# Neighbouring images overlapped in embedding and quantising, and one logits stage with the router matrix stationary

**Profile.** One profiled execution on the slowest core, in us unless ns is written; L12 is line 12 of the kernel. 1 busy time (PEld: TensorE's weight loads), 2 busy tenths in 40 slices (PEclk: granted clock), 3 DMA queues, 4 the chain that ended last, 5 costly groups with the idle time before them and its releaser, 6 DMA issues. The chain is left out here.

```text
span 5275.0 us, 94703 instructions
## 1 busy us (share of the span) xinstructions
PE 3491.9 (66%) x26570; PEld 2468.3 (47%) x26571; DVE 3402.5 (65%) x9227; ACT 2500.9 (47%) x5519; POOL 1961.8 (37%) x2715
## 2 busy tenths in 40 slices
PE   6773554555555555545588848889898987740798
PEld 5663332232233223234588824555555546640687
DVE  2322558999999999974499955555555556631354
ACT  0100006666666666631255526666666654411354
POOL 0001006667667766731000004433333435408333
PEclk8776555555555555555699969999999998855899
DMA  2221000000000000030000015555555541113111
GB/s 56 47 49 20 0 0 7 9 10 10 9 10 10 9 10 10 9 91 16 12 0 0 0 49 176 178 172 172 168 173 172 171 148 43 61 33 107 44 48 38
DMA packets 358174, 309.73 MB, mean 59 GB/s; under 512 B 137374, under 2 KB 346963, under 8 KB 358026
## 3 DMA queue, kind: packets, MB, share of 16 engines
q1 hardware_dynamic: 346314, 294.43, 19.0%
q0 software_dynamic: 11712, 13.78, 0.9%
HBM read 146.79 MB, written 162.72 MB: 59 GB/s over the span
## 5 line engine op out<-in xcount | busy, mean ns | idle before, releaser
L588 POOL TENSOR_SCALAR e_bits<-e_bits,c 128x274 int32<-128x274 int32 x384 | 484.9, 1279 | 0.0
L597 POOL TENSOR_SCALAR probs<-e_bits,gfac 128x274 f16<-128x274 f32 x864 | 447.1, 518 | 63.8
L654 PE MATMUL psS<-k,q 16*128 16x274 f16 x768 | 156.6, 404 | 448.2 <-DVE e_bits L851 448.2
L851 DVE SCALAR_TENSOR_TENSOR e_bits<-psS,bias,t 128x274 int32<-128x274 f32 x864 | 394.5, 494 | 0.0
L754 ACT ACTIVATE t<-psS,bias 128x274 int32<-128x274 f32 x864 | 380.3, 486 | 15.6
L837 DVE TENSOR_REDUCE mx<-psS 128x2 f32<-128x548 f32 (+1 forms) x480 | 320.6, 668 | 72.7 <-PE psS L654 71.0
L209 PE MATMUL psO<-tokW,patchT 128*92 128x192 f32 x1152 | 283.5, 425 | 118.9 <-DVE patchT L242 116.7
L751 ACT ACTIVATE bias<-mx,fbias 128x2 f32<-128x2 f32 (+1 forms) x480 | 142.1, 296 | 464.1 <-DVE mx L837 462.1
L2464 PE MATMUL rpsA<-rxs,rw 128*128 128x274 f16 (+1 forms) x1920 | 338.6, 288 | 30.1 <-DVE rxs L2831 14.4
L2856 DVE CUSTOM_DVE_ANT_0 rs<-rpsS,rbias 128x274 f32<-128x274 f32 x576 | 233.3, 438 | 183.6 <-issue 176.0
L2417 POOL TENSOR_TENSOR rnm<-rmx,rminus 128x2 f32<-128x2 f32 (+1 forms) x320 | 62.1, 194 | 730.1 <-DVE rmx L2856 631.7
(11 more groups left out here) (437 smaller groups left out, 8998.4 us busy)
## 6 DMA issues: line engine op xcount, KB each, us to landing
rel_scratch<-rpos SPq DMA_DIRECT2D x256, 401.0 KB, 3.1
rbias<-rel_scratch SPq DMA_DIRECT2D x256, 274.0 KB, 3.2
patches<-in_x SPq DMA_DIRECT2D x448, 42.0 KB
ctx_scratch<-ctxs SPq DMA_DIRECT2D x96, 137.0 KB, 2.0
cin<-ctx_scratch SPq DMA_DIRECT2D x32, 411.0 KB, 3.2
rel_scratch<-rpos SPq DMA_DIRECT2D x64, 200.5 KB, 2.7
sorted_scratch<-g1zero SPq DMA_DIRECT2D x90, 98.0 KB
f2xs<-sorted_scratch SPq DMA_DIRECT2D x45, 196.0 KB, 2.5
```

The lines of the kernel that those rows point to most:

```text
L588: last = nc.gpsimd.tensor_scalar(e[:, p, t, :], e[:, p, t, :], S.c1[:, :], 2.0 ** 23, ALU.mult, ALU.max)
L597: last = nc.gpsimd.tensor_scalar(pr[:, p, t, 0:N], ef[:, p, t, :], g[:, p, t:t + 1], PROB_BIAS, ALU.mult, ALU.add)
L851: last = nc.vector.scalar_tensor_tensor(e[:, p, 2 * j + i, :], psS[:, slot, i, 0:N], b2[:, slot, i:i + 1], t16[:, slot, i, :], ALU.add, AL ...
```

**Starting point.**

- median of 3 executions: 5278.95 us (5276.65 to 5286.36)
- profiled execution: 5276.75 us, span 5275.0 us
- busy: TensorE, VectorE, ScalarE, GpSimd: 66%, 65%, 47%, 37%
- embedding: patch transposes, first and last start: 15.1 and 438.3 us
- embedding, start of one projection to the next, around 260 us: 251.05 to 264.80 us
- quantising: start of one image's transposes to the next: 623.31 to 631.56 us
- first router: token transposes, first and last start: 2417.1 and 2558.3 us
- second router: token transposes, first and last start: 4572.3 and 4710.4 us
- second router: DMAs that clear the scratch: issued 4569.55 us on, for 69.25 us
- granted TensorE clock: embedding (100 to 480 us), quantising, first logits: 0.72 to 0.74, 0.50, 0.50

**Task.**

```python
h = tok(x / 255)                      # 196 patches x 768 @ W[768, 192] + b, class token, positions
h = concat([h, txt], axis=1)          # 32 images x 274 tokens x 192
# attention with integers: LayerNorm, then one scale for all of it
s_x = max(|LN(h)|) / 127; x_int = clip(round(LN(h) / s_x))
qkv_int = x_int @ wq_int.T + round(b_qkv / (s_x * s_wq))
s_qkv = max(|qkv_int * s_x * s_wq|) / 127      # a maximum over all images
h = h + attention(...)
# first mixture: 4 experts, 192 hidden
logits = LN(h) @ router_w + router_b; idx = argmax(softmax(logits)); h = h + (expert idx of LN(h)) + LN(h)
h = h + attention_with_relative_positions_and_gelu_layer(LN(h))
# second mixture: 8 experts, 768 hidden
logits = LN(h) @ Ws + bs; h = h + (expert argmax of LN(h)) * max(softmax(logits))
```

**Change tried.** The loops of embedding and quantising are skewed: TensorE transposes image b + 1 ahead of the matmuls of image b, and the copies out, the quantising on VectorE and the loads follow. The first and last two images are taken out of the loops. Two memsets of `xT` move from the quantising stage to that of the weights. The logits of both routers are computed in a new stage, `router_logits`, two images apart: the router matrix is stationary, the 276 token columns of an image move, ScalarE adds the bias, and 96 small transposes at the end turn the logits back. The choice of the experts stays in `gates` and `route`. The helpers `images`, `has` and `since` stand in each of the three stages; those of the first are shown. Blank lines are left out.

```diff
+        def images(eng, image):
+            for b in range(2):
+                image(b, b)
+            with eng.Fori(1, B // 2 - 1) as i:
+                for p in range(2):
+                    image(i * 2 + p, p)
+            for b in range(B - 2, B):
+                image(b, b % 2)
+        def has(b, ahead):
+            return not isinstance(b, int) or b + ahead < B
+        def since(b, n):
+            return not isinstance(b, int) or b >= n
...
+            def load(b, p):
+                if since(b, 2):
+                    sp.wait_ge(tr_done, reached(b - 1))
+                for r in range(GRID):
+                    g, q = r // 7, r % 7
+                    sp.dma_start(patches[GRID * q:GRID * (q + 1), p, g, :].rearrange("w (r c) -> w r c", r=PATCH),
+                                 xv[bass.ds(b, 1), r, :, :, :].rearrange("b w r c -> (b w) r c")).then_inc(x_in[p], 16)
+            def text(b, p):
+                if since(b, 2):
+                    sp.wait_ge(h_ready, reached(b * 3 - 3))
+                sp.dma_start(add2[T2P:TR, p, :], txt[bass.ds(b, 1), :, :].rearrange("b n c -> (b n) c")).then_inc(txt_in[p], 16)
+            def image(b, p):
+                if has(b, 2):
+                    load(b + 2, p)
+                if has(b, 1):
+                    text(b + 1, 1 - p)
+            load(0, 0)
+            load(1, 1)
+            text(0, 0)
+            images(sp, image)
...
-            with pe.Fori(0, B // 2) as i:
-                for p in range(2):
-                    pe.wait_ge(x_in[p], reached(i * (16 * GRID) + 16 * GRID))
-
-                    pe.wait_ge(pt_act, reached(i * 4 + 2 * p))
-                    pe.wait_ge(pt_dve, reached(i * 4 + 2 * p))
-                    for g in range(2):
-                        for k in range(PD // 128):
-                            last = nc.tensor.transpose(psT[:, 2 * g + k // 3, 98 * (k % 3):98 * (k % 3) + 98],
-                                                       patches[0:98, p, g, 128 * k:128 * (k + 1)], S.ident[0:98, 0:98])
-                    last.then_inc(tr_done, 1)
-
-                    pe.wait_ge(pt_act, reached(i * 4 + 2 * p + 2))
-                    pe.wait_ge(pt_dve, reached(i * 4 + 2 * p + 2))
-                    pe.wait_ge(h_ready, reached(i * 6 + 3 * p))
-                    for t in range(NT):
-                        for k in range(PD // 128):
-                            last = nc.tensor.matmul(psO[0:TR, t, 0:C], patchT[:, p, k, TS * t:TS * t + TR], Wt[:, k, :],
-                                                    start=(k == 0), stop=(k == PD // 128 - 1))
-                    last.then_inc(mm_done, 1)
+            def transposed(b, p):
+                pe.wait_ge(x_in[p], reached(b * (8 * GRID) + (16 - 8 * p) * GRID))
+                if since(b, 1):
+                    pe.wait_ge(pt_act, reached(b * 2))
+                    pe.wait_ge(pt_dve, reached(b * 2))
+                for g in range(2):
+                    for k in range(PD // 128):
+                        last = nc.tensor.transpose(psT[:, 2 * g + k // 3, 98 * (k % 3):98 * (k % 3) + 98],
+                                                   patches[0:98, p, g, 128 * k:128 * (k + 1)], S.ident[0:98, 0:98])
+                last.then_inc(tr_done, 1)
+            def image(b, p):
+                if has(b, 1):
+                    transposed(b + 1, 1 - p)
+                pe.wait_ge(pt_act, reached(b * 2 + 2))
+                pe.wait_ge(pt_dve, reached(b * 2 + 2))
+                if since(b, 1):
+                    pe.wait_ge(h_ready, reached(b * 3))
+                for t in range(NT):
+                    for k in range(PD // 128):
+                        last = nc.tensor.matmul(psO[0:TR, t, 0:C], patchT[:, p, k, TS * t:TS * t + TR], Wt[:, k, :],
+                                                start=(k == 0), stop=(k == PD // 128 - 1))
+                last.then_inc(mm_done, 1)
+            transposed(0, 0)
+            images(pe, image)
...
+            def patches_out(b, p):
+                act.wait_ge(tr_done, reached(b + 1))
+                if since(b, 2):
+                    act.wait_ge(mm_done, reached(b - 1))
+                for j in range(2):
+                    nc.scalar.activation(patchT[:, p, 3 * j:3 * j + 3, 1:99],
+                                         psT[:, j, 0:294].rearrange("p (k n) -> p k n", k=3), ACT.Copy).then_inc(pt_act, 1)
+            def image(b, p):
+                if has(b, 1):
+                    patches_out(b + 1, 1 - p)
+            patches_out(0, 0)
+            images(act, image)
...
+            def patches_out(b, p):
+                dve.wait_ge(tr_done, reached(b + 1))
+                if since(b, 2):
+                    dve.wait_ge(mm_done, reached(b - 1))
+                for j in range(2):
+                    nc.vector.tensor_copy(patchT[:, p, 3 * j:3 * j + 3, 99:197],
+                                          psT[:, 2 + j, 0:294].rearrange("p (k n) -> p k n", k=3)).then_inc(pt_dve, 1)
+            def image(b, p):
+                if has(b, 1):
+                    patches_out(b + 1, 1 - p)
+                dve.wait_ge(mm_done, reached(b + 1))
+                dve.wait_ge(txt_in[p], reached(b * 8 + (16 - 8 * p)))
+                if since(b, 2):
+                    dve.wait_ge(h_kept, reached(b - 1))
+                for t in range(NT):
+                    a = addend[:, t, :] if t < 2 else add2[:, p, :]
+                    nc.vector.scalar_tensor_tensor(rows[:, p, t, :], psO[0:TR, t, 0:C], 1.0 / 255.0,
+                                                   a, ALU.mult, ALU.add).then_inc(h_ready, 1)
...
+            patches_out(0, 0)
+            images(dve, image)
...
+        @block.gpsimd
+        def _(pool):
+            nc.gpsimd.memset(S.xT[CK:KA, :, :], 1.0).then_inc(x_set, 1)
+            nc.gpsimd.memset(S.xT[0:CK, :, B * N:(B + 1) * N], 0.0).then_inc(x_set, 1)
...
-            nc.gpsimd.memset(S.xT[CK:KA, :, :], 1.0).then_inc(memset_ok, 1)
-            nc.gpsimd.memset(S.xT[0:CK, :, B * N:(B + 1) * N], 0.0).then_inc(memset_ok, 1)
...
-            pe.wait_ge(memset_ok, reached(3))
-            with pe.Fori(0, B // 2) as i:
-                for p in range(2):
-                    pe.wait_ge(xq_ready, reached(i * 2 + p + 1))
-                    pe.wait_ge(xt_ready, reached(i * 2 + p))
-                    for k in range(2):
-                        for t in range(NT):
-                            last = nc.tensor.transpose(psX[0:CK, k, TR * t:TR * t + TR], xq[:, p, t, CK * k:CK * k + CK], S.identb[0:TR, 0:TR])
-                    last.then_inc(tr_done, 1)
-                    pe.wait_ge(xt_ready, reached(i * 2 + p + 1))
-                    for ch in range(8):
-                        m = 128 if ch < 6 else CK
-                        if ch % 2 == 0:
-                            pe.wait_ge(z_read, reached(i * 8 + 4 * p + ch // 2))
-                        cols = bass.ds(i * (2 * N) + p * N, N)
-                        nc.tensor.matmul(psZ[0:m, ch % 4, 0:N], S.wT[0:CK, 0, 128 * ch:128 * ch + m], S.xT[0:CK, 0, cols], start=True, stop=False)
-                        nc.tensor.matmul(psZ[0:m, ch % 4, 0:N], S.wT[0:KA, 1, 128 * ch:128 * ch + m], S.xT[0:KA, 1, cols], start=False, stop=True).then_inc(z_ready, 1)
+            pe.wait_ge(memset_ok, reached(1))
+            def transposed(b, p):
+                pe.wait_ge(xq_ready, reached(b + 1))
+                if since(b, 1):
+                    pe.wait_ge(xt_ready, reached(b))
+                for k in range(2):
+                    for t in range(NT):
+                        last = nc.tensor.transpose(psX[0:CK, k, TR * t:TR * t + TR], xq[:, p, t, CK * k:CK * k + CK], S.identb[0:TR, 0:TR])
+                last.then_inc(tr_done, 1)
+            def image(b, p):
+                if has(b, 1):
+                    transposed(b + 1, 1 - p)
+                pe.wait_ge(xt_ready, reached(b + 1))
+                for ch in range(8):
+                    m = 128 if ch < 6 else CK
+                    if ch % 2 == 0 and (since(b, 1) or ch > 2):
+                        pe.wait_ge(z_read, reached(b * 4 + (ch // 2 - 1)))
+                    nc.tensor.matmul(psZ[0:m, ch % 4, 0:N], S.wT[0:CK, 0, 128 * ch:128 * ch + m], S.xT[0:CK, 0, bass.ds(b * N, N)], start=True, stop=False)
+                    nc.tensor.matmul(psZ[0:m, ch % 4, 0:N], S.wT[0:KA, 1, 128 * ch:128 * ch + m], S.xT[0:KA, 1, bass.ds(b * N, N)], start=False, stop=True).then_inc(z_ready, 1)
+            transposed(0, 0)
+            images(pe, image)
...
+            def quantised(b, p):
+                for t in range(NT):
+                    ix = bass.ds(b * NT + t, 1)
+                    last = nc.vector.tensor_scalar(xf[:, p, t, :], S.h[:, ix, :].rearrange("p a c -> p (a c)"), S.mean[:, ix], S.rq[:, ix], ALU.subtract, ALU.mult)
+                last.then_inc(xf_ready, 1)
+                dve.wait_ge(xf_ready, reached(b + 1))
+                if since(b, 2):
```

(193 more changed lines are left out.)

112 lines of the change are left out of this document (9 added, 103 removed).

**Estimate beforehand.** It took each image's chain through the engines as the bound in embedding, quantising and logits. Savings of 170 + 92 + 16 + 40 + 38 = 356 us gave about 4923 us; forecast 4925 us, range 4850 to 5030.

**Effect.** Change in run time: -7.3%.

The changed kernel takes 4896.48 us (median of 4 executions, 4894.91 to 4903.79), against 5280.3 us before: ratio 0.9275, interval 0.9259 to 0.9291. The profiled execution took 4897.22 us, its span 4895.5 us.

What follows compares the result with a forecast made beforehand.

Steps and rivals of the forecast that it cites:

- The wait costs twice in embedding, by its length and by the clock: Embedding: 3.83 us of waiting for patch copies per image, behind which the clock stands at 0.50, halving the matmul records.
- The projection's 36 records take 4.5 us at the high clock: Embedding: if the clock stays high, TensorE's projection takes 4.5 us an image, against 8.86 us of work before.
- If the clock holds, SyncE's issue of the patch loads bounds an image at 7.8 us, 190 us saved: Embedding: 6.86 us for 14 loads plus text and waits make 7.8 us an image, 190 us saved.
- the 110 us of a falling clock: Embedding: if the clock still falls, 8.86 + 1.4 = 10.3 us an image, 110 us saved; 170 was taken.
- The transposes ahead of a projection do it: Embedding: with the next transposes ahead of a projection, only about 1.4 us stays between two projections.
- VectorE bounds quantising at 5.4 us, 92 us saved: Quantising: with VectorE and TensorE overlapped, VectorE bounds an image at about 5.4 us instead of 8.3, 92 us saved.
- The memset goes under the weight loads, 16 us: Quantising: VectorE's first operation waited for a 15.2 us memset; moved under the weight loads, it saves 16 us more.
- The routers save 40 and 38 us, because two wide matmuls are shorter than six narrow ones: Router logits: two 276-column matmuls replace six, 2.7 us an image instead of 4.5; 40 and 38 us saved after costs.
- Nothing else changes: Remaining stages: no stage outside embedding, quantising, the moved memset and the routers changes its time.

**Why the prediction was right, and where its steps missed.**

Forecast were 4925 us (4850 to 5030) and faster; measured were 4896.48 us against 5280.3 us. The sum of the forecast was 356 us, the measured gain 384 us. The main cause is the end of the chain in which each image passed alone through the engines: embedding became 180.6 us shorter, quantising 104.0 us, the two routers together 73.7 us, and the moved memsets brought 16.8 us. With embedding's old form put back alone, that stage took 178.7 us longer; with the quantising loop's old form put back alone, that loop took 107.0 us longer; with the routers' old operands put back and only the overlap kept, the routers were still 57.1 and 52.8 us shorter than before.

- **The wait costs twice in embedding, by its length and by the clock.** Right. The old kernel waited about 3.8 us before each projection, and the clock then stood at 0.50 for the start of it. When TensorE was given extra matmuls in that wait, whose results nobody reads, with the chain left as it was, a projection fell from 8.86 to 6.08 us, the granted clock rose from 0.72-0.74 to 0.98 and embedding was 84.4 us shorter. So about half of embedding's gain is clock. The Trainium skill, "TensorE: Matmul & The Clock Gate", section "HAM oscillation — how this bites in real kernels", tells of a kernel whose TensorE waits between bursts and starts each of them at the low clock; embedding's trace before agrees (0.50 behind each wait, 1.00 later).
- **The projection's 36 records take 4.5 us at the high clock.** Missed: 6.02 us. The step took 16 records in a stretch of 2 us as a rate. But records overlap (329 ns is the mean of one, while 36 of them take 6.02 us, one per 167 ns), and a stretch also counts those that reach over its edges, here transposes too. So TensorE is almost the bound: an image took 7.8 us, and 7.3 us when the loads could not hold it up. That the missed size did no harm to the stage's forecast was luck, for the loads were slower still, by 0.5 us.
- **If the clock holds, SyncE's issue of the patch loads bounds an image at 7.8 us, 190 us saved.** Right in kind and size: the clock held, an image took 7.8 us, and 180.6 us were saved. The sum took 170 us, between this and the 110 us of a falling clock, so its term was 10.6 us low. With half of the loads issued by ScalarE an image took 7.3 us and the kernel 4885.57 us. The Trainium skill, "Trainium Kernel Development and Optimization", section "Key Constraints", says that issuing DMAs from several engines saves only the time of issue; this run agrees, as the kernel gained 10.9 us and the rate rose only from 84 to 89 GB/s.
- **The transposes ahead of a projection do it.** Incomplete. With TensorE's order alone undone, the kernel took 4959.9 us and embedding 59.7 us more; 119.0 of the 178.7 us come from the order of the other engines. By the waits in the traces it was VectorE's: its copies no longer stand behind the statistics, the wait before a projection was 1.72 us even with TensorE in its old order, and against the old embedding all projections together lost 62.0 us of waiting and 56.9 us of the work that the low clock stretches. TensorE waited for patch loads only ahead of the first image, before and after that move. Between two projections of the changed kernel 1.6 us are left (7.66 us from start to start, less 6.02), where 1.4 were forecast.
- **VectorE bounds quantising at 5.4 us, 92 us saved.** Missed by size and by engine: an image took 4.9 us, 104.0 us were saved, and TensorE is the busiest (123.16 of 130 us, VectorE 104.96). The stretch that was read, 590 to 850 us, reached over the end of the stage at 788 us into the attention, where VectorE is busier. Within the stage the row before says 95.90 us of VectorE in 190 us, 4.2 us of the 8.3 us an image takes, and 4.8 us of TensorE:

```profile
590.00:780.00 190.00, 109.68 (x506) 62.33 (x506) 95.90 (x180) 18.49 (x92) 0.00 (x0) 0.50 0.00 0
```

- **The memset goes under the weight loads, 16 us.** Right: 16.8 us. With the old quantising loop and only the memsets moved, the first transposes stood 13.6 us behind the scaling of the weights, against 29.7 us before.
- **The routers save 40 and 38 us, because two wide matmuls are shorter than six narrow ones.** The sums were nearly right (39.2 and 34.5 us), but partly by luck, and the reason was wrong. In the first router the loop from the first to the last transposes of tokens saved 48.9 us (141.2 to 92.3) where 58 were forecast, and what follows it grew by 9.7 us where 18 were; the two misses cancel. The four records of a wide pair take 2.00 us, not 1.5 (again a rate counted from records), and an image 3.0 us, not 2.7. TensorE's matmuls are busy 60.9 us before and 63.9 us after, and 7.8 us of transposes back come on top. With the overlap kept and the tokens stationary as before, the first router took 123.4 instead of 141.3 us and the kernel 4866.84 us: the overlap brings the gain, and the swap with its transposes back takes about 18 us of it in each router.
- **Nothing else changes.** Nearly: the unchanged stages differ by 3.4 us in all (4.8 + 1.5 - 2.9).

**What to carry to other kernels.**

Where one item at a time passes through several engines, look first at what stands in each in-order queue between two pieces of the busiest engine's work: moving VectorE's copies ahead of its statistics brought, by the waits in the traces, 119.0 us, and transposing one image ahead then 59.7 us. Price a TensorE wait at its length plus the half-rate start behind it, if the granted clock falls there. Take rates from a start-to-end of one whole piece, never from counts in a short stretch, keep stretches inside one stage, and time a swap of operands apart from the overlap it comes with: here it lost.

**What the runs showed of the hardware that I had not expected.**

- A busy TensorE does not by itself have the high clock. Both forms of the logits kept it 100% busy for 70 us and quantising 95% for 130 us, all at a granted clock of 0.50 (1.2 GHz); embedding at 90% (71.95 of 80 us) had 1.00 (2.4 GHz). The Trainium skill's "TensorE: Matmul & The Clock Gate", section "What's actually happening", gives 2.4 GHz to a busy state; embedding agrees, quantising and the logits by their busy rows do not, and the measurement decides. What differs between these streams of work, operand shape or type, was not isolated.
- f32 records of 276 columns with 4 stationary columns took 0.50 us each (2.00 us for 4) at a granted clock of 0.50; 12 records with 4 moving columns and 92 stationary ones, 1.90 us at the same clock, were no slower.
- With the patch loads issued from two queues the DMA engines' share rose from 0.44 to 0.68, while the rate rose only from 84 to 89 GB/s, about as much as images came faster (7.3 instead of 7.8 us).
- The relative attention and the layer behind it took 1441 us in the changed kernel but 1462 us with the old embedding in it, and 1468 us (2879.0 to 4347.4) with the extra work added as well, with the same code and TensorE busy the same time in the first two. The kernel before, with the same embedding, has 1443 us, and four other edits of the changed kernel, none with the old embedding, have 1444 to 1446 us. The cause stays open; a total time can carry some 20 us that the edit under test did not make.
